# Attention rows with queries on partitions, weights transposed by DMA, projections of the next heads between the rows

**Profile.** The page is one execution under the profiler, slowest core; times in us unless marked ns, Lnnn a source line. Parts: engine busy times, 40 slices in busy tenths (PEclk is TensorE's granted clock), DMA queues, the critical chain, the costliest instruction groups (busy, mean ns, idle before and its releaser), DMA issues.

```text
span 2787.6 us, 30406 instructions; the slowest of 8 cores (2768.8 to 2787.6 us)
## 1 busy us (share of the span) xinstructions
PE 2401.0 (86%) x11894; PEld 1179.4 (42%) x12096; DVE 800.7 (29%) x1266; ACT 544.6 (20%) x668; POOL 103.2 (4%) x137
## 2 busy tenths in 40 slices
PE   1377969697888888849899999999999998998998
PEld 0244526253535353514344444444444443443444
DVE  2504150414232322362412132234223229200000
ACT  4513141414141413221411111111111110000000
POOL 0000000000000000050000000000000000000000
PEclk9998989898999999979999999999999999999999
DMA  6422020202112020524244444444444457556331
GB/s 180 134 46 46 1 46 1 46 10 37 23 24 37 10 46 1 166 38 99 91 76 75 73 74 72 72 75 76 76 76 76 73 88 127 101 101 128 76 91 50
DMA packets 33850, 190.54 MB, mean 68 GB/s; under 512 B 4144, under 2 KB 4144, under 8 KB 13616
## 3 DMA queue, kind: packets, MB, share of 16 engines
q0 software_dynamic: 18000, 134.75, 28.9%
q1 hardware_dynamic: 15712, 53.83, 6.2%
HBM read 306.53 MB, written 16.78 MB: 116 GB/s over the span
## 4 chain that ended last, share of the span: by engine, by line
PE 77%; DVE 10%; DMA 5%; ACT 3%; issue 3%; DVEq 0%; SPq 0%; ACTq 0%; POOL 0%; POOLq 0%
PE pfd L456 32%; PE pfd L484 12%; PE pfd L361 8%; PE pfd L338 8%; PE pfd L348 4%; DVE arena L541 4%; PE pfd L379 3%; PE pfd L381 3%; PE pfd L393 3%; PE pfd L410 2%; DMA out<-arena 2%; ACT arena L666 2%; DMA arena<-x_spill 1%; DVE arena L562 1%; DMA arena<-x 1%
## 5 line engine op out<-in xcount | busy, mean ns | idle before, releaser
L456 PE MATMUL pfd<-arena 128*128 128x512 bf16 x4013 | 893.5, 380 | 11.9 <-DVE arena L570 5.3
L456 PEld LDWEIGHTS pfd<-arena 128*128 128x128 bf16 x4096 | 401.4, 98 | 493.5 <-issue 13.0
L484 PE MATMUL pfd<-arena 128*128 128x512 bf16 x2007 | 450.0, 384 | 35.3 <-DVE arena L617 18.2
L484 PEld LDWEIGHTS pfd<-arena 128*128 128x128 bf16 x2048 | 201.5, 99 | 283.8 <-issue 49.6
L666 ACT ACTIVATE arena<-pfd 128x1024 bf16<-128x1024 f32 (+1 forms) x256 | 230.4, 916 | 465.1 <-PE pfd L393 462.5
L379 PE MATMUL pfd<-arena 128*128 128x512 bf16 x432 | 178.3, 413 | 163.2 <-DVE arena L543 145.3
L602 DVE TENSOR_TENSOR arena<-arena,pfd 128x512 bf16<-128x512 bf16 x128 | 87.9, 687 | 640.2 <-PE pfd L456 627.0
L338 PE MATMUL pfd<-arena 128*128 128x512 bf16 x1007 | 222.7, 381 | 20.7 <-DMA arena<-wk 19.9
L562 DVE TENSOR_TENSOR arena<-arena 128x512 bf16<-128x512 bf16 (+1 forms) x256 | 163.2, 639 | 223.4 <-ACT arena L666 223.2
L361 PE MATMUL pfd<-arena 128*128 128x256 bf16 x2048 | 224.9, 273 | 0.0
L361 PEld LDWEIGHTS pfd<-arena 128*128 128x128 bf16 x2048 | 200.4, 98 | 24.9
(11 more groups left out here) (49 smaller groups left out, 975.9 us busy)
## 6 DMA issues: line engine op xcount, KB each, us to landing
arena<-w POOLq DMA_DIRECT2D x96, 1024.0 KB, 10.1
arena<-x SPq DMA_DIRECT2D x24, 1024.0 KB, 8.0
arena<-wo POOLq DMA_DIRECT2D x4, 2048.0 KB, 19.2
arena<-wq POOLq DMA_DIRECT2D x8, 1024.0 KB, 10.1
arena<-wk POOLq DMA_DIRECT2D x8, 1024.0 KB, 16.4
arena<-wv POOLq DMA_DIRECT2D x8, 1024.0 KB, 22.3
x_spill<-arena SPq DMA_DIRECT2D x8, 1024.0 KB, 4.5
arena<-x_spill SPq DMA_DIRECT2D x32, 256.0 KB, 6.3
```

Source lines behind the costliest of these rows:

```text
L456: ins = e.matmul(pf(2 * (u % 2) + half)[:, :], w13_s[hb % 3][:, half * D + dc * 128:half * D + (dc + 1) * 128], xln2T3[:, dc, qb * 512:(qb ...
L484: ins = e.matmul(pf(t)[:, :], hid[loc[i]][:, t * 128:(t + 1) * 128], w2_s[m % 8][:, j * 512:(j + 1) * 512], start=(k == 0 and j == 0), sto ...
```

**Old kernel.**

| what | value |
|---|---|
| time, median of 3 runs | 2910.84 us (2787.74 to 2973.78) |
| profiled execution: its own time / span of the slowest core | 2789.37 us / 2787.6 us |
| spans of the 8 cores | 2768.8 to 2787.6 us |
| busy, share of the span | PE 86%, DVE 29%, ACT 20%, POOL 4% |
| V blocks of the first group begin (chain of waits) | 199.15 us |
| V blocks of the second group begin (chain of waits) | 325.05 us |
| output projection: TensorE 112.95 us busy in | 1250 to 1374 us |
| up projection: TensorE 912.96 us busy in | 1374 to 2295 us |
| down projection: TensorE 449.98 us busy in | 2295 to 2788 us |

**Reference program.**

```python
B, T, D_MODEL = 4, 2048, 2048; NUM_HEADS, HEAD_SIZE = 16, 128; H = 8192
q, k, v = (query @ w + b for each of w_q, w_k, w_v)          # 16 heads of 128
logits = einsum('bthd,bThd->bhtT', q, k) * rsqrt(128)
logits = logits - 1e10 * (1 - (i >= j))                      # causal
weights = softmax(logits, axis=-1)
attn = einsum('bhtT,bThd->bthd', weights, v)
out = attn @ w_o + b_o
hidden = fwht(silu(x @ W1.T) * (x @ W3.T))                   # Walsh-Hadamard over 8192
x = x + attention(layernorm(x))
x = x + (hidden of layernorm(x)) @ W2.T
```

**Modification.** Which rows a core owns changes: instead of one half of the sequence, every second chunk of 128 rows, 8 query chunks in all; the host orders `x` so that the owned chunk comes first in each pair. Query chunk i then needs the key chunks 0 to 2i+1 on either core. The mask is one 128x256 tile of 0 and -1e10, added by a matmul with the identity.

Attention goes by rows: 8 query chunks a head, 128 rows in all. A row has 128 queries on partitions and 256(i+1) keys on the free axis, in four PSUM banks of which there is one set. VectorE takes the negated row maximum, ScalarE does Exp with it as bias and sums the row, VectorE multiplies by the reciprocal and writes bf16, and the sync queue transposes the result to keys on partitions with one DMA. Four transposed rows make a quad, for which TensorE multiplies by V. The matmuls with ones, the 0/1 masks and the reciprocals of 128x512 are gone.

The projections of the next group stand between the rows, in shares `FILL` that grow with the row, in two PSUM banks; Q, K, V have two buffers each. The projections of group 0 stand between the tiles of the first layernorm. The last group has none beside it. The residual rows of `x` (8 MB) are loaded by the sync queue, issued behind the transpose of the last group's first row.

```diff
+FILL = [8 + 8 * (i + 1) / 3 for i in range(8)]        # 8 blocks of 16 matmuls x 512 = 16 each
+def fill_after(step, part):
+    total = 2 * sum(FILL)
+    done = sum(FILL[k % 8] for k in range(step)) + FILL[step % 8] * part
+    return 320.0 * done / total
...
 # sync
+            for row in range(N_ROW):
+                i = row % 8
+                n_c = 2 * (i + 1)
+                if row >= 8:
+                    e.wait_ge(t_av, row // 8 * 2 - 1 + i // 4)
+                e.wait_ge(v_pb, row + 1)
+                e.dma_start_transpose(out=pT[i // 4][:, 0:n_c, (i % 4) * 128:(i % 4 + 1) * 128],
+                                      in_=p_b[row % 2][:, 0:n_c * 128]).then_inc(s_pT[row % 2], 16)
+                if row == N_ROW - 16:
+                    e.wait_ge(t_proj, len(proj))
+                    for t in range(NQC):
+                        e.dma_start(out=x1[:, t * D:(t + 1) * D],
+                                    in_=x_h[2 * t * 128:(2 * t + 1) * 128, :]).then_inc(s_res, 16)
...
 # tensor
+            def scores(row):
...
+                if row > 0:
+                    e.wait_ge(a_exp, row)
+                for lo in range(0, n, 512):
+                    hi = min(lo + 512, n)
+                    e.matmul(S_ps[:, lo:hi], qT[g % 2][:, hh * TQ + i * 128:hh * TQ + (i + 1) * 128],
+                             kT[g % 2][:, hh * T + lo:hh * T + hi], start=True, stop=(hi < n))
+                e.matmul(S_ps[:, n - 256:n], identb[:, :], mask_s[:, :], start=False, stop=True).then_inc(t_s, 1)
+            def values(quad):
...
+                for row in (last - 1, last):
+                    e.wait_ge(s_pT[row % 2], 16 * (row // 2 + 1))
...
+                n_c = 16 if half else 8
+                for c in range(n_c):
+                    lo = max(c // 2 - 4 * half, 0) * 128
+                    ins = e.matmul(pf(7)[:, lo:512], v_s[par][:, c * 256 + hh * 128:c * 256 + (hh + 1) * 128],
+                                   pT[half][:, c, lo:512], start=(c == 0), stop=(c == n_c - 1))
+                ins.then_inc(t_av, 1)
...
+                for step in range(16):
+                    row = (g - 1) * 16 + step
+                    scores(row)
+                    run_to(step, 0.4)                 # blocks of the next group's K, Q, V
+                    run_to(step, 0.7)
+                    if av_of(row) is not None:        # at steps 5 and 9 (mod 8: 5 and 1)
+                        values(av_of(row))
+                    run_to(step, 1.0)
...
 # vector
+            for row in range(N_ROW):
...
+                e.tensor_reduce(out=rs(row, 0), in_=S_ps[:, 0:n], axis=AX.X, op=ALU.max,
+                                negate=True).then_inc(v_max, 1)
+                ...                                   # add the bias to V blocks ended in parts 0, 1
+                e.wait_ge(a_exp, row + 1)
+                own.inc(e.reciprocal(rs(row, 2), rs(row, 1)))
...
+                if row >= 2:
+                    e.wait_ge(s_pT[row % 2], 16 * (row // 2))
+                e.tensor_scalar(out=p_b[row % 2][:, 0:n], in0=p_f[row % 2][:, 0:n], scalar1=rs(row, 2),
+                                scalar2=None, op0=ALU.mult).then_inc(v_pb, 1)
...
 # scalar
+            for row in range(N_ROW):
...
+                e.activation(out=p_f[row % 2][:, 0:n], in_=S_ps[:, 0:n], func=AF.Exp,
+                             bias=rowst[:, 4 * (row % 4):4 * (row % 4) + 1],
+                             accum_out=rowst[:, 4 * (row % 4) + 1:4 * (row % 4) + 2]).then_inc(a_exp, 1)
+                ...                                   # evict K, Q blocks by part; evict a quad
```

More of the change, by code:

```diff
@@ L14 @@
 ALU = mybir.AluOpType
+AX = mybir.AxisListType
 D = 2048
@@ L92, in up_items, with projection_items, item_cost @@
     return [(0, 0), (1, 0), (0, 1), (1, 1)] + [(hb, qb) for hb in range(2, NHB) for qb in range(2)]
-def chunk_js(c):
-    return (0, 1) if c < 4 or c >= 8 else (1,)
+def projection_items():
+    items = []
+    for tb in range(4):
+        items += [(0, "k", hh, tb) for hh in range(2)] + [(0, "q", hh, tb) for hh in range(2)]
+        items += [(0, "v", tc, 0) for tc in range(4 * tb, 4 * tb + 4)]
+    for g in range(1, NG):
+        items += [(g, "k", hh, tb) for hh in range(2) for tb in range(4)]
+        items += [(g, "q", hh, qb) for hh in range(2) for qb in range(2)]
+        items += [(g, "v", tc, 0) for tc in range(NTC)]
+    return items
+FILL = [8 + 8 * (i + 1) / 3 for i in range(8)]
[3 more added lines that the diff above has]
+    return 320.0 * done / total
+def item_cost(item):
+    return 8.0 if item[1] == "v" or item[0] == 0 and item[1] == "q" else 16.0
 def build_nc():
@@ L121, in build_nc @@
     item_no = {x: i for i, x in enumerate(items)}
+    proj = projection_items()
+    first_of = [[i for i, x in enumerate(proj) if x[0] == g][0] for g in range(NG)] + [len(proj)]
+    kq_no, v_no = [], []
+    for x in proj:
+        kq_no.append((kq_no[-1] if kq_no else 0) + (x[1] != "v"))
+        v_no.append((v_no[-1] if v_no else 0) + (x[1] == "v"))
+    ended = {}
+    for g in range(1, NG):
+        cost, it = 0.0, first_of[g]
+        for step in range(16):
+            for part in range(3):
+                ended[g, step, part] = []
+                while it < first_of[g + 1] and cost + item_cost(proj[it]) <= fill_after(step, (0.4, 0.7, 1.0)[part]) + 1e-6:
+                    cost += item_cost(proj[it])
+                    ended[g, step, part].append(it)
+                    it += 1
     es = contextlib.ExitStack()
@@ L157, in build_nc @@
-        pt = view(182 * KB, BF16, 8 * 1024)
+        w_s = [view(o * KB, BF16, NDC * 256) for o in (104, 112, 168)]
+        kT = [view(o * KB, BF16, 2 * T) for o in (120, 140)]
+        qT = [view(o * KB, BF16, 2 * TQ) for o in (128, 148)]
+        v_s = [view(o * KB, BF16, NTC * 256) for o in (132, 152)]
+        p_f = [view(o * KB, F32, T) for o in (160, 168)]
+        p_b = [view(o * KB, BF16, T) for o in (176, 4)]
+        pT = [view(196 * KB, BF16, 8 * 512).rearrange("p (c q) -> p c q", c=8),
+              view(180 * KB, BF16, 16 * 512).rearrange("p (c q) -> p c q", c=16)]
@@ L178, in pf @@
+        outb = [view(o * KB, F32, 512) for o in (162, 164, 166, 168)]
+        ps = es.enter_context(nc.psum_tensor("ps", [128, 4096], F32))[:, :]
+        PF = [ps[:, i * 1024:(i + 1) * 1024] for i in range(4)]
+        S_ps = ps[:, 2 * 512:6 * 512]
         def pf(i):
-            return PF[i // 2][:, (i % 2) * 512:(i % 2 + 1) * 512]
+            return ps[:, i * 512:(i + 1) * 512]
         def pbf(i):
-            return PF[i // 2][:, :].bitcast(BF16)[:, (i % 2) * 1024:(i % 2 + 1) * 1024]
+            return ps.bitcast(BF16)[:, i * 1024:(i + 1) * 1024]
@@ L209, in build_nc, with av_of @@
         a_stat, a_sd, a_kq, a_exp = sem("a_stat"), sem("a_sd"), sem("a_kq"), sem("a_exp")
+        a_av = sem("a_av")
         a_stat2, a_sd2 = sem("a_stat2"), sem("a_sd2")
         a_silu, a_h = sem("a_silu"), sem("a_h")
-        t_xln, t_kq, t_v, t_lg, t_av = sem("t_xln"), sem("t_kq"), sem("t_v"), sem("t_lg"), sem("t_av")
+        t_xln, t_proj, t_s, t_av = sem("t_xln"), sem("t_proj"), sem("t_s"), sem("t_av")
+        s_pT = [sem(f"pT{i}") for i in range(2)]
         t_o, t_xln2 = sem("t_o"), sem("t_xln2")
         t_gate, t_lin, t_h, t_w2, t_o2 = sem("t_gate"), sem("t_lin"), sem("t_h"), sem("t_w2"), sem("t_o2")
-        KQ_G = 12
-        N_EXP = NH * 16
+        N_ROW = NH * 8
+        N_AV = NH * 2
+        NB = 2
+        def av_of(step):
+            if step % 8 == 5:
+                return step // 8 * 2
+            if step % 8 == 1 and step > 8:
+                return step // 8 * 2 - 1
+            return None
         def st(i, k):
@@ L280, in _ @@
-            e.wait_ge(t_kq, NG * KQ_G)
+            e.wait_ge(s_x[3], 16)
+            for dst, src, s in ((w_s[0], wk_h, s_wk), (w_s[1], wq_h, s_wq), (w_s[2], wv_h, s_wv)):
+                e.dma_start(out=dst[:, :], in_=src[0:128, :]).then_inc(s, 16)
+            for g in range(1, NG):
+                for k, (src, s, n_before) in enumerate((
+                        (wk_h, s_wk, first_of[g - 1] + 12 if g > 1 else first_of[1] - 6),
+                        (wq_h, s_wq, first_of[g]),
+                        (wv_h, s_wv, first_of[g] + 8))):
+                    e.wait_ge(t_proj, n_before)
+                    e.dma_start(out=w_s[(3 * (g - 1) + k) % 2][:, :],
+                                in_=src[g * 128:(g + 1) * 128, :]).then_inc(s, 16)
@@ L288, in _ @@
[L288 to L292, removed]
+                for k in range(2):
+                    half = x1[:, t * D + k * 1024:t * D + (k + 1) * 1024]
+                    ins = e.tensor_tensor(out=half, in0=half, in1=bob_s[k][:, :], op=ALU.add)
+                ins.then_inc(p_bias, 1)
@@ L293, in _ @@
+            e.wait_ge(t_av, N_AV)
+            for n in (2, 3):
+                e.dma_start(out=wo_s[n][:, :], in_=wo_h[n * 128:(n + 1) * 128, :]).then_inc(s_wo[n], 16)
             for hb in range(NHB):
```

(150 more changed lines are left out.)

278 lines of the change are left out of this document (68 added, 210 removed).

**Predicted.** TensorE bounds filled groups: rows start near 170 us, seven groups take 651, the last 115, so the output projection begins near 936, not 1250, and loses 15; 300 saved, 2788 to 2490 us. Predicted 2500 us, 2410 to 2680.

**Effect.** Run time went down by 10.0%.

The changed kernel takes 2509.37 us (median of 4 runs, 2505.44 to 2513.28). Against the kernel before, run on the same chip, the ratio is 0.8997, with a 95% interval of 0.8972 to 0.9023. The profiled execution spans 2506.9 us on its slowest core, 280.7 us less than the 2787.6 us of before. (Ratios compare executions in the same state of the chip; the medians of the kernel before contain others.)

The account below looks back on a forecast made before the run.

Parts of the forecast that it names:

- A group at 93 us: Seven groups with the next projections as fill: TensorE needs 88 us each, 93 us with bank stalls, 651 us for seven.
- The stall term: In the seven filled groups, bank stalls were to raise a group from 88 us of TensorE work to 93 us.
- mild risk: In attention, a row's transpose arriving too late for its quad would cost 3 us a head, 50 us.
- The chain hides behind the fill: Longest row of a filled group: scores, maximum and Exp take 4.7 us with hand-overs, against 6.4 us of fill.
- The row named for the maximum: Profile row cited for the row maximum: 425 ns for 256 keys from PSUM, giving near 2.3 us for 2048.
- Rows start near 170 us: Group 0's projections sink into the layernorm stage, where TensorE is busy 29.83 of 140 us, so rows start near 170 us.
- The last group: Attention of the last group, without fill: 115 us from its chains, its end and the residual's loads.
- 16 chains of 4.2 us: Last group, without fill: its 16 rows each run a chain of 4.2 us.
- an end of 8 us: End of the last group: 8 us for the last transpose and values.
- 40 us for the residual loads: Last group: about 40 us because the residual's 8 MB go ahead of its transposes in the same queue.
- The bias additions: At the output projection: it loses 15 us to the bias additions, which now come late.
- The transposes as the way to a slower kernel: Row transposes: 147,000 pieces of 256 bytes at 176 ns each cost 1620 us, 3350 us in all; slower 0.15.

**Why the prediction was right.**

The main cause of the 10% gain is that the next group's projections now stand between the rows of attention, where TensorE used to wait, together with less matmul work in attention. The seven groups that have such projections beside them fell from 132.3 to 93.0 us each, 275 of the 281 us: 153 us of it is busy time of TensorE, 122 us idle time. Two experiments take this apart. The kernel before with the interleaved query chunks alone took 2693.27 us, 93 us less. The changed kernel (with plain copies for its transposes, 2523.52 us) took 2854.59 us once the projections stood apart from the rows, 2% more than the kernel before. Attention by rows is thus a loss by itself, 77.3 us for the 16 rows of a group against some 62 us before and some 50 us with the interleaved chunks alone (132.3 and 120.5 less 70 of projections), and the filling turns it into a gain. Whether the filling would gain as much without the rows, in attention as it was before, was not tested.

Point by point:

- **A group at 93 us.** The forecast was 88 us of matmuls and 5 us of stalls; measured were 93.0 us, with TensorE busy 88.8 us. The stall term came out by luck: it was put down to the two PSUM banks, and no wait of the projection matmuls for a bank shows in the seven groups. The waits were for transposed weights, 26.9 us in seven groups, 3.8 us a group. The prediction had named that wait only as a mild risk, at 3 us a head; it was 1.9 us.
- **The chain hides behind the fill.** The maximum of 2048 keys was put at 2.3 us and measured 2.29, Exp at 2.0 and measured 1.97. In the filled groups no score matmul waited for Exp. The row named for the maximum, 425 ns for 256 keys, does not give 2.3 us by itself: scaled by length it would be 3.4 us. A part of the time does not grow with the length: 256 keys took 419 ns in the changed kernel, eight times as many 2292 ns.
- **Rows start near 170 us.** Measured 171.1. With the first group's projections moved behind the layernorm the rows started at 206 us and the kernel took 34 us more, so their place between the layernorm tiles is what gives this.
- **The last group.** Forecast 115 us: 16 chains of 4.2 us (67), an end of 8 us, 40 us for the residual loads. Measured 127.6 us, and each term was off.
  - The chains took 77 us: from 822.0 to the end of the last Exp at 937.1 there are 115.1 us, less 38.3 us in which VectorE waited for DMAs. The 16 unfilled rows of a group with the projections apart took the same 77.3 us. At least part of it is the clock, which the sum left at full speed: granted at 0.58 to 0.60 here. The five score and mask matmuls of the last row took 2.1 us in place of 1.0 at 0.22 us for 512 columns, and the sixteen V matmuls ahead of every third row of a head 4.5 to 5.3 us in place of 2.97.
  - The end took 12.6 us, from the last Exp to the output projection at 949.65: scaling, transpose, 5.1 us of V matmuls, eviction.
  - The waits for DMAs, 38.3 us, are near the 40 of the sum by luck. Spreading the loads over the rows took 20 to 25 us off the last group: that much is the burst. A wait of about 10 us (8.8 in the changed kernel, 11.9 with the loads spread) is not; its cause was not tested. And the reason given, that the loads stand ahead of the transposes in the same queue, is wrong in the main: issued from the GpSimd queue they cost nearly the same (2518.03 against 2523.52 us). What holds the rows up is that the 16 DMA engines are full, at 301 GB/s and a share of 1.01.
- **The bias additions.** Forecast a loss of 15 us, measured a wait of 14.6 us at the output projection, of the 15.7 us that this stage grew. TensorE waited for the first residual additions on VectorE, and these for GpSimd's bias additions, which began at 947.3 us. The mechanism was right.
- **The transposes as the way to a slower kernel.** The risk was priced at 176 ns for each 256-byte piece. The queue now has 150,672 packets more, and its time went from 6.2% of 2787.6 us to 15.0% of 2506.9 us, 203 us more on each of 16 engines: 21.6 ns a packet, an eighth. The 176 ns were a mean over packets of 3.4 KB, and a price per packet taken from large ones does not hold for small ones.

The misses are small and mostly the last group's: 12.6 us there, under 2 us in the other terms together, and 4.6 us because the output projection of before was taken to begin at 1250 us and began at 1245.4. The sum said 2490 us, the forecast 2500, the measurement 2509.

**What to carry to other kernels.**

Where an engine-to-engine chain (matmul, maximum, Exp) leaves TensorE idle, put independent matmuls into it in shares that follow the length of the chain, and count what is left without them: here the same matmuls took 330 us more when they stood apart. Look at the stretch that has no such work left: what the filling hid comes back there, and the matmuls themselves take longer there, at a granted clock of 0.58 here. Bulk loads that fall into a stretch of small, urgent DMAs should be spread over it, which took 20 us off here; another queue hardly protected the small ones (5 us, within the noise).

**What the runs showed of the hardware.**

- A DMA that transposes 2-byte data in SBUF landed at a median of 4.0 us for 128 x 256 to 128 x 2048 elements, a plain copy of the same pieces at 3.8 us; only its issue was longer, 1.43 against 0.59 us. The Trainium skill, "Advanced Engine Details and Errata", section "X-Bar Transpose (TRN2)", says that transposing DMAs are as fast as regular ones; by the time to landing these runs agree.
- The Trainium skill, "VectorE: DVE Perf Modes", section "The three transpose paths", gives 1309 ns for one 128x128 block by DMA. A row has 9 such blocks on average and landed at a median of 4.0 us, latency included, so blocks in one DMA cost far less than that each; the measurement decides.
- TensorE's granted clock was 1.00 (the 2.4 GHz level) through 66.3 us of projections and 0.60 on average in the 77.3 us of unfilled rows just before; in 25 us of full idleness in the last group it was 0.50, the 1.2 GHz level. So an unfilled chain costs twice, by its waits and by slower matmuls: the same matmuls kept TensorE busy for 101.2 us in such a group and for 88.8 us in a filled one.
- In the kernel before, VectorE's bf16 multiplications of 128x512 in SBUF took 424 ns on the mean, and 1715 ns in the last group, in which GpSimd was adding the bias for 36.8 us. That the two engines hindered each other is an inference from the times.
- With eight loads of 1 MB under way, the small DMAs of the rows landed after up to 37.6 us behind them in the same queue, up to 32.0 us with the loads in another queue, and up to 16.2 us with the loads spread.
- Plain copies left the filled groups longer than transposes did, 93.9 against 92.7 us on the mean of the cores. No run here explains it.
